# Top-2 experts on the chosen rows only, through a table in DRAM

### Which function is being tuned?

```python
def _L1_ffn_ref(x, router, experts_gate, experts_up, experts_down, shared_gate, shared_up, shared_down):
    b, s, h = x.shape                      # 16, 256, 256; experts: 8 of width 128; shared: width 256
    shared_act = silu(einsum('bsh,hd->bsd', x, shared_gate))
    shared_out = einsum('bsd,dh->bsh', shared_act * einsum('bsh,hd->bsd', x, shared_up), shared_down)
    router_probs = softmax(einsum('bsh,he->bse', x, router), axis=-1)
    topk_probs, topk_idx = jax.lax.top_k(router_probs, 2)
    coef = jnp.sum(one_hot(topk_idx, 8) * topk_probs[..., None], axis=2)
    gate = einsum('th,ehd->etd', x_flat, experts_gate)
    up = einsum('th,ehd->etd', x_flat, experts_up)
    expert_out = einsum('etd,edh->eth', silu(gate) * up, experts_down)
    routed = einsum('eth,te->th', expert_out, coef)
    return routed.reshape(b, s, h) + shared_out

x = x + _L1_ffn_ref(_layernorm(x), ...)
x = x + _L2_xattn_ref(_layernorm(x), ctx_1024, ctx_1024, mask, ...)
...
x = x + _L3_ffn_ref(_layernorm(x), ...)
return x
```

### What does the change do?

The L1 ffn stage computes the shared expert for every row as before, batch by batch. It also writes each normalised row to a table in DRAM, `slots`, once for each of its two chosen experts, at a place counted per expert (an indirect transfer of 128 rows from GpSimd, four for each batch). Then it walks the table in 39 tiles of 256 rows (`TILES`), one expert each: a tile is loaded, multiplied by the weights of its expert, whose number TensorE reads from SBUF into a register, and stored in the same place. The coefficients are computed once, at the end. The L2 attention gathers the two results of each row by indirect transfers, also from GpSimd, and VectorE adds them with their coefficients to x ahead of the layer norm. The table, 34,560 rows of 1 KB, is set to zero during the L0 ffn stage. The loops of the L2 attention on VectorE and GpSimd and those of the L1 ffn stage are unrolled. The last stage stores each batch when it is done, and the transfer behind it is gone.

```diff
+        self.SLOTS, self.CLEARS = 135 * 2 * P, 6
+        self.slots = nc.dram_tensor("slots", (self.SLOTS, D), F32, kind="Internal").ap()
+        self.slot_at, self.coef = sb("slot_at", [P, B, 2 * TB], I32), sb("coef", [P, NT, 2], F32)
+        self.picked = self.w_ffn[:, 4608:4608 + 2 * 2 * TB * D].rearrange("p (r i d) -> p r i d", r=2, i=2 * TB)
...
 def attention(core, name, prefetch):
...
+            def combine(b, p):
+                v.wait_ge(c.picked_in[p], b * 8 * CH + (2 - p) * 8 * CH)
+                for k in range(2):
+                    for t in range(TB):
+                        if k == 1:
+                            v.wait_ge(combined, upto(b, CH, t + 1))
+                        row = c.x[:, b * TB + t, :]
+                        v.scalar_tensor_tensor(row, c.picked[:, p, 2 * t + k, :], c.coef[:, b * TB + t, k:k + 1], row,
+                                               ALU.mult, ALU.add).then_inc(combined, 1)
+                apart(v, c, combined, upto(b, CH))
...
                 if exists(g):
+                    if combines:
+                        combine(g, p)
                     norm.dve_stats(v, g, p)
...
+            def gather(b, i):
+                if not combines or not exists(b):
+                    return
+                if b >= 2:
+                    g_.wait_ge(combined, CH * (b - 1))
+                at = bass.IndirectOffsetOnAxis(c.slot_at[:, b, i:i + 1], 0)
+                g_.indirect_dma_start(c.picked[:, b % 2, i, :], None, c.slots[:, :], at).then_inc(c.picked_in[b % 2], 16)
...
                 if exists(f):
                     scale(f, q, 0)
+                if combines:
+                    gather(b + 3, 0)
                 if exists(g):
                     diag(g, p)
+                if combines:
+                    gather(b + 3, 1)
                 if exists(f):
                     scale(f, q, 1)
+                if combines:
+                    gather(b + 3, 2)
...
 def moe_top2(core, name, prefetch):
...
+    TILES = 2 * B * S // ROWS + E - 1
+    R, RI = 3, 6
...
+            def load(n):
+                row[n] = sp.value_load(row_at[0:1, n:n + 1], min_val=0, max_val=c.SLOTS - ROWS)
+                since(sp, row_turned, n - RI + 1)
+                sp.dma_start(rows_in[:, n % RI, :, :], rows_of(row[n])).then_inc(rows_loaded[n % RI], 16)
+
+            def store(n):
+                sp.wait_ge(out_done, n + 1)
+                sp.dma_start(rows_of(row[n]), rows_out[:, n % R, :, :]).then_inc(rows_stored[n % R], 16)
...
+            def expert_gate_up(n):
+                e = expert[n] = pe.value_load(expert_at[0:1, n:n + 1], min_val=0, max_val=E - 1)
+                pe.wait_ge(row_lo_done, n + 1)
+                pe.wait_ge(hid_done, 2 * B)
+                since(pe, e_hid_done, n - 1)
+                for t in range(2):
+                    rows = slice(t * P, (t + 1) * P)
+                    for k in range(KC):
+                        last = split3(pe, c.ps[:, GU_BANK + n % 2, t * G2:(t + 1) * G2],
+                                      [x[:, n % 2, k, rows] for x in xt],
+                                      [w[:, k, bass.ds(e * G2, G2)] for w in gu], k == 0, k == KC - 1)
+                last.then_inc(e_banked, 1)
...
+            turn_rows(0)
+            turn_rows(1)
+            for n in range(TILES):
+                expert_gate_up(n)
+                if n + 2 < TILES:
+                    turn_rows(n + 2)
+                if n >= 1:
+                    expert_down(n - 1)
+                turn_hidden(n)
+            expert_down(TILES - 1)
...
+            for b in range(B):
+                rank(b)
+                if b >= 1:
+                    add_y(b - 1)
+                hidden(b, 0)
+                if b + 1 < B:
+                    xt_low(b + 1)
+                hidden(b, 1)
+                places(b)
+                low(b, 0)
+                low(b, 1)
+                if b < EXTRA:
+                    split(len(SHARED) + b, len(SHARED) + b + 1)
+                if b + 3 < B:
+                    stats(b + 3)
...
+            def scatter(b):
+                g.wait_ge(placed_done, PLACE * (b + 1))
+                for t in range(TB):
+                    for k in range(2):
+                        at = bass.IndirectOffsetOnAxis(slots[:, b, 2 * t + k:2 * t + k + 1], 0)
+                        g.indirect_dma_start(c.slots[:, :], at, xn[:, b % R, t, :], None).then_inc(scattered[b % R], 16)
...
 def moe_gelu(core, name, prefetch):
...
+            for b in range(B):
+                sp.wait_ge(x_done, b + 1)
+                sp.dma_start(c.io["out"][b * S:(b + 1) * S, :].rearrange("(t p) d -> p t d", p=P),
+                             c.x[:, b * TB:(b + 1) * TB, :]).then_inc(c.stored, 16)
+            sp.wait_ge(c.stored, 16 * B)
...
+def clear_slots(core, sp):
+    n = core.SLOTS // P // core.CLEARS
+    for i in range(core.CLEARS):
+        rows = core.slots[i * n * P:(i + 1) * n * P, :].rearrange("(n p) d -> p n d", p=P)
+        sp.dma_start(rows, core.zero_rows[:, :].unsqueeze(1).broadcast_to([P, n, D])).then_inc(core.slots_clear, 16)
...
-        with nc.Block() as block:
-            @block.sync
-            def _(sp):
-                sp.dma_start(io["out"].rearrange("(t p) d -> p t d", p=P), core.x[:, :, :]).then_inc(core.x_loaded, 16)
-                sp.wait_ge(core.x_loaded, 32)
```

More of the change, by code:

```diff
@@ L1215, in _ @@
             keys_low(KC, NW)
-            batches(v, step, LEAD - 1, TAIL)
+            if combines:
+                for b in range(1 - LEAD, B + TAIL):
+                    step(b, b % 2)
+            else:
+                batches(v, step, LEAD - 1, TAIL)
         @block.scalar
@@ L1362, in step @@
                     scale(f, q, 0)
+                if combines:
+                    gather(b + 3, 0)
                 if exists(g):
                     diag(g, p)
+                if combines:
+                    gather(b + 3, 1)
                 if exists(f):
                     scale(f, q, 1)
+                if combines:
+                    gather(b + 3, 2)
                 if exists(g):
                     repeat(g, p)
+                if combines:
+                    gather(b + 3, 3)
                 if exists(f):
                     scale(f, q, 2)
-            batches(g_, step, LEAD, TAIL)
+            if combines:
+                for i in range(CH):
+                    gather(0, i)
+                for b in range(-LEAD, B + TAIL):
+                    step(b, b % 2)
+            else:
+                batches(g_, step, LEAD, TAIL)
 def split_weights(v, a, raw, hi, lo, n, pieces, hi_done, split_done, chosen=None):
@@ L1396, in moe_top2 @@
     J = E + 2
[L1397 to L1401, removed]
+    G2 = 2 * F
+    GU, DN = KC * J * G2, J * D
+    W = 512
+    SHARED = (E * G2 // W, (J + E) * G2 // W, (GU + E * D) // W)
+    PIECES = [*SHARED, *(i for i in range((GU + DN) // W) if i not in SHARED)]
+    EXTRA = len(PIECES) - len(SHARED)
+    ROWS = 2 * P
+    PER_E = B * S // ROWS
+    TILES = 2 * B * S // ROWS + E - 1
+    R, RI = 3, 6
+    LOG_BANK, PRE_BANK, GU_BANK, Y_BANK = 1, 2, 3, 5
+    TURNED_BANK, OUT_BANK = 1, 5
+    CH = 2 * TB
     with ExitStack() as ctx:
@@ L1433, in moe_top2 @@
[L1433 to L1438, removed]
@@ new lines, in moe_top2 @@
+        run, bases = sb("run", [P, E]), sb("bases", [P, E])
+        st, mv, ve = sb("st", [P, 2, TB, 6]), sb("mv", [P, 2, TB, 2]), sb("ve", [P, 2, TB])
+        rstd, shift = sb("rstd", [P, 2, TB]), sb("shift", [P, 2, TB])
+        xn = sb("xn", [P, R, TB, D])
+        xt = [sb("xt_hi", [P, 2, KC, S], F32R), sb("xt_lo", [P, 2, KC, S], F32R)]
+        logit, top = sb("logit", [P, TB, E]), sb("top", [P, TB, 8])
+        top_at, top_at_f = sb("top_at", [P, TB, 8], U32), sb("top_at_f", [P, CH])
+        below, powed = sb("below", [P, NT, E + 2]), sb("powed", [P, NT, E + 2])
@@ new lines, in moe_top2 @@
+        denom, inv = sb("denom", [P, NT]), sb("inv", [P, NT])
+        one_hot, member = sb("one_hot", [P, CH, E]), sb("member", [P, TB, E], BF16)
+        place, placed, slot = sb("place", [P, TB, E]), sb("placed", [P, CH, E]), sb("slot", [P, CH])
+        slots, coef = c.slot_at, c.coef
+        gate, hid = sb("gate", [P, 2, S]), sb("hid", [P, 2, S])
+        hid_s = [sb("hid_hi", [P, 2, S], F32R), sb("hid_lo", [P, 2, S], F32R)]
+        count, filled, tiles_of = sb("count", [1, E]), sb("filled", [1, E, PER_E]), sb("tiles_of", [1, E])
@@ L1443, in moe_top2, with since, rows_of @@
+        STATS = 2 * TB + 1
+        RANK = 2 * TB + 5
+        PLACE = 5
+        TABLE = 13
+        def since(eng, s, n):
+            if n > 0:
+                eng.wait_ge(s, n)
+        def rows_of(row):
+            return c.slots[bass.ds(row, ROWS), :].rearrange("(t p) d -> p t d", p=P)
         block = ctx.enter_context(nc.Block())
@@ L1447, in _ @@
             prefetch(sp)
+            for i in range(R):
+                sp.wait_ge(scattered[i], 16 * CH * len(range(i, B, R)))
```

(183 more changed lines are left out.)

410 lines of the change are left out of this document (207 added, 203 removed).

### Where does the old version spend its time?

One profiled execution on the slowest core, in us unless ns is written; L12 is line 12 of the kernel. 1 busy time (PEld: TensorE's weight loads), 2 busy tenths in 40 slices (PEclk: granted clock), 3 DMA queues, 4 the chain that ended last, 5 costly groups with the idle time before them and its releaser, 6 DMA issues. The chain is left out here.

```text
span 2339.6 us, 45525 instructions
## 1 busy us (share of the span) xinstructions
PE 1921.6 (82%) x13714; PEld 1632.1 (70%) x13714; DVE 1702.8 (73%) x3944; ACT 1145.4 (49%) x3006; POOL 995.4 (43%) x1173
## 2 busy tenths in 40 slices
PE   3998476667888699999988999458889688878997
PEld 2776465655666499999975666358888466658997
DVE  2555899967999756556548889567777599977775
ACT  2332577755666533333326666333333366655554
POOL 0000133324666344444435556367777366642221
PEclk7999789987999899999999999769999899998998
DMA  5000000001000000000010000000000100000002
GB/s 171 1 0 16 3 0 0 0 25 44 1 0 0 18 1 1 0 0 0 0 38 1 0 0 0 19 0 1 0 0 1 36 1 0 0 0 2 0 0 73
DMA packets 27291, 26.60 MB, mean 11 GB/s; under 512 B 2545, under 2 KB 26437, under 8 KB 27205
## 3 DMA queue, kind: packets, MB, share of 16 engines
q1 hardware_dynamic: 27205, 25.54, 3.5%
HBM read 21.34 MB, written 4.19 MB: 11 GB/s over the span
## 5 line engine op out<-in xcount | busy, mean ns | idle before, releaser
L1350 POOL TENSOR_TENSOR L_prob<-L_raw,L_inv 128x512 f32<-128x512 f32 x192 | 205.1, 1068 | 289.7 <-DVE L_inv L1166 289.7
L1739 POOL TENSOR_TENSOR L1f_hid_lo<-L1f_hid,L1f_hid_hi 128x256 fp32r<-128x256 f32 x160 | 118.0, 742 | 221.2 <-ACT L1f_hid_hi L1700 221.2
L84 PE MATMUL ps<-L1f_xt_hi,L1f_w_hi 128*128 128x256 f32 x640 | 185.2, 289 | 0.3 <-DVE L1f_w_lo L1385 0.3
L1264 ACT ACTIVATE L_pt<-ps 128x512 f32<-128x512 f32 x192 | 114.8, 598 | 143.1 <-PE ps L1003 139.0
L1694 ACT ACTIVATE L1f_gate<-ps 128x256 f32<-128x256 f32 x160 | 61.6, 385 | 250.8 <-PE ps L84 250.8
L84 PE MATMUL ps<-L1f_xt_hi,L1f_w_lo 128*128 128x256 f32 x640 | 180.9, 283 | 0.0
L84 PE MATMUL ps<-L1f_xt_lo,L1f_w_hi 128*128 128x256 f32 x640 | 180.9, 283 | 0.0
L1149 DVE TENSOR_REDUCE L_neg_max<-ps 128x8 f32<-128x616 f32 x192 | 152.6, 795 | 35.0 <-PE ps L987 33.9
L1618 DVE TENSOR_TENSOR L1f_hid<-L1f_gate,ps 128x256 f32<-128x256 f32 x160 | 67.2, 420 | 140.6 <-ACT L1f_gate L1694 140.6
L84 PE MATMUL ps<-L3f_xt_hi,L3f_w_hi 128*128 128x256 f32 x512 | 149.4, 292 | 5.5 <-DVE L3f_w_lo L1385 5.5
L1971 ACT ACTIVATE L3f_act<-ps,expert_b 128x256 f32<-128x256 f32 x256 | 107.6, 471 | 91.1 <-PE ps L84 91.1
(11 more groups left out here) (346 smaller groups left out, 6785.9 us busy)
## 6 DMA issues: line engine op xcount, KB each, us to landing
x_resid<-in_x SPq DMA_DIRECT2D x1, 4096.0 KB, 17.0
out_x<-x_resid SPq DMA_DIRECT2D x1, 4096.0 KB, 13.5
w_ffn<-in_w_t SPq DMA_DIRECT2D x2, 1024.0 KB, 8.7
w_ffn<-in_expert_w SPq DMA_DIRECT2D x2, 1024.0 KB, 6.5
ctx_t<-in_ctx_t SPq DMA_DIRECT2D x1, 1232.0 KB, 5.4
L0x_hq_tok<-in_ctx SPq DMA_DIRECT2D x1, 1232.0 KB
w_att<-in_W_qv SPq DMA_DIRECT2D x1, 1024.0 KB, 5.4
w_ffn<-in_experts_gate SPq DMA_DIRECT2D x2, 512.0 KB, 4.5
```

What stands on the lines that cost most here:

```text
L84: last = pe.matmul(out, lhs[a], rhs[b], start=start and i == 0, stop=stop and i == 2)
L1264: a.activation(pt[:, m, :, t * P:(t + 1) * P], c.ps[:, PT_BANK + n % 2, :].rearrange("p (i s) -> p i s", i=NP), ACT.Copy).then_inc(pt_done, 1)
L1350: g_.tensor_tensor(prob[:, n, 0:HC * C64].rearrange("p (h s) -> p h s", s=C64), src[:, :, 0:C64], by.broadcast_to([P, HC, C64]), ALU.mult)
L1739: g.tensor_tensor(hid_s[1][:, r, :], hid[:, r, :], hid_s[0][:, r, :].bitcast(F32), ALU.subtract).then_inc(hid_lo_done, 1)
```

### How long did it take before?

| what | us |
|---|---|
| time before, median of 3 runs (2340.88 to 2345.25) | 2343.36 |
| the profiled execution's own time | 2341.45 |
| its span in the trace | 2339.6 |
| TensorE matmul busy | 1921.6 (82%) |
| VectorE busy | 1702.8 (73%) |
| ScalarE busy | 1145.4 (49%) |
| GpSimd busy | 995.4 (43%) |

### Did it help?

New time over old: 0.9646, so faster.

The kernel took 2259.67 us (median of 4 runs, 2256.72 to 2261.12) against 2342.12 us before (median of 4): 0.9646 of the time, 95% interval 0.9629 to 0.9663. The profiled execution has a span of 2256.5 us against 2339.6 us before, 83.1 us less.

What follows compares the result with a forecast made beforehand. TensorE was taken to pace the top-2 expert stage, with VectorE setting the shared part's end after the change. 2343 - 105 + 42 + 5 - 10 = 2275 us, 8 times in 10 between 2205 and 2350.

Steps and rivals of the forecast that it cites:

- its three main terms: Whole kernel: L1 ffn stage 105 us less, L2 attention 42 us more, last store 10 us less.
- The size of that gain: L1 ffn stage (top-2 experts): 310 us in place of 415 us, 105 us less.
- The step that failed: Shared part of the L1 ffn: VectorE, no longer TensorE, sets the end, 9.5 us a batch, 152 us in all.
- A tile of the walk: L1 ffn walk: 18 matmuls, six transposes and a nearly hidden ScalarE and VectorE chain, 3.4 us, 133 us in all.
- The rest of the stage: L1 ffn stage: a start, a hand-over through DRAM and an end, 25 us.
- The attention: L2 attention: four additions on VectorE and four gathers on GpSimd lengthen a batch by 2.6 us, 42 us in all.
- the hand-over: Counted beside the L2 attention's longer batches: costs 5 us more.
- The last store: End of the kernel: of the last store's 13.5 us, 10 go.
- The clearing of the table: Behind the L0 ffn stage: clearing 35 MB at 246 GB/s takes 145 us.
- The way to the other side: GpSimd held 3 us per indirect transfer: shared part 14 us a batch, attention 21.5, kernel about 2398 us; slower overall 0.18.

### Why was the prediction right, and where its terms were off?

The kernel became faster because the stage of the top-2 experts lost 127.8 us with the work of experts that nobody chose; the attention gave 55.8 us of it back, and the last store gained 11.7 us. The forecast of 2275 us for a measured 2259.67 us had the right sign, and the signs of its three main terms held; two sizes and two of its reasons did not. That the total came within 15 us is in part luck: the gain was put 23 us too low and the loss in the attention 9 us too low, and the two errors partly cancel.

**What made the kernel faster.** The stage of the top-2 experts went from 410.8 to 282.9 us, 127.8 us less, and that is more than the whole gain of 83 us. It is the work of the experts that nobody chose. With nothing but the matmuls of seven experts cut in the kernel before, the kernel took 2258.4 us, 85 us less; with those experts' steps on ScalarE, VectorE and GpSimd cut as well, 2217.4 us, 126 us less. So the matmuls, which the forecast named, are the larger part, but not all (each of the two runs was timed once, and the steps were not cut without the matmuls). TensorE was 99% busy before, yet as soon as half of its matmuls were gone a batch stopped at 19.6 us, where the 103 that stayed needed an estimated 12.4 us (103 x 0.12), held by the other engines and a granted clock of 0.86 of TensorE's full speed. The change takes that second limit away too, since the chain through ScalarE and VectorE now runs twice a batch for the shared expert and once for each of 39 tiles, in place of ten times a batch.

**The size of that gain, forecast 105 us.** The step that failed was that in the shared part VectorE, and no longer TensorE, would set the pace, at 9.5 us a batch. Most batches took 7.02 us, with TensorE 94% busy and VectorE 88%: the many small operations of VectorE were counted with waits between them, but followed each other about every 0.2 us or less, so the 16 batches come to 112 us and not 152. TensorE's busy 6.6 us of such a batch are more than the 36 wide matmuls that were counted, some 4.3 us at 0.12 us each; routing and transposes make up the rest. A tile of the walk was forecast at 3.4 us and took 3.48, 136 us in all. The rest of the stage (start, slower batches, hand-over, end) was put at 25 us and took 35. The stage before was taken as 415 us and was 410.8.

**The attention, forecast 42 us for longer batches and 5 us for the hand-over, measured 55.8.** The reason given for the 42 us was two-fold, additions on VectorE and gathers on GpSimd. The first holds: with gathers and additions both left out the stage fell back to 287.5 us, and the additions alone make 50.1 us of the kernel's time (2255.4 us with them, 2205.3 us without, no gathers in either). The second does not: with the gathers left out the kernel took 2255.4 us, 4 us less than with them, hardly more than the scatter of the runs; the stage lost 5.2 us, 4.7 of them ahead of its first maximum, which is about the 5 us that the hand-over was to cost. Two sizes were missed inside the first: four additions take 2.53 us and not 1.7 us while GpSimd scales probabilities beside them, and the wait that they cause TensorE (2.4 us a batch for the normalised rows) is followed, in every second batch of the run without gathers, by some 3 us at half the clock, which make that batch 1.5 us longer.

On the longer additions the Trainium skill, "SBUF — State Buffer", section "Who interferes with whom", says that a VectorE instruction with two inputs in SBUF contends with a GpSimd instruction that reads SBUF, and that the later one waits for the other to finish. The addition has two such inputs, x and the gathered row, and the trace agrees, four additions taking 1.67 us alone and 2.53 us beside GpSimd. With the additions cut to 8 columns the waiting is plain: one that started 0.07 us behind a product of GpSimd took 1.02 us and ended 0.02 us behind it, where four took 0.63 us with GpSimd idle.

**The last store, forecast 10 us, measured 11.7.** The end came 2.9 us after the last addition in place of 14.6 us.

**The clearing of the table, put at 145 us behind the L0 ffn stage.** It is hidden as forecast, and faster: the DMA engines move 376 GB/s from 240 to 330 us where 246 GB/s were assumed, and the L1 ffn stage starts at 797.2 us against 797.1 us before.

**The way to the other side, 2398 us (its own terms add up to about 2393).** It needed an indirect transfer that holds GpSimd for 3 us. One holds it for about 1 us, with 0.3 us to the next, in the timeline of GpSimd after the change:

```profile
852.39 1.29 POOL L1977 DMA_INDIRECT slots<-L1f_xn,slot_at  x1 [0.64 <-DVE slot_at L1745]
853.99 0.96 POOL L1977 DMA_INDIRECT slots<-L1f_xn,slot_at  x1 [0.30 <-issue]
```

### What carries over to other kernels?

Work that an engine saves is worth what the next limit of its stage allows: before counting on it, ask what each of the other engines does for the same item, and whether the change takes that away too. An addition put on an engine that is 89% busy can cost more than its own time where another engine waits behind it: here 3.3 us a batch for 1.7 us of additions, because they are longer beside GpSimd's products, and because in some batches the wait is followed by a slow TensorE clock. Price the parts by leaving each out, and both: leaving out the gathers that looked dear on GpSimd brought 4 us, leaving out the plain additions as well another 50 us.

### What did the runs show of the hardware that was not expected?

A float32 matmul with 8 columns stands as far from the next as one with 256, where the trace lists a weight load of 128x128 for each; in bf16, with such a load each as well, it does not. TensorE's timeline of the kernel after, two matmuls of bf16 that count the rows of each expert, two routing matmuls and two of the shared expert:

```profile
850.30 0.17 PE L1581 MATMUL ps<-L1f_member,L1f_every 128*128 128x8 bf16 x1
850.33 0.17 PE L1582 MATMUL ps<-L1f_member,L1f_earlier 128*128 128x8 bf16 x1
...
851.20 0.25 PE L84 MATMUL ps<-L1f_r_hi,L1f_xt_lo 128*128 128x8 f32 x1
851.31 0.25 PE L84 MATMUL ps<-L1f_r_hi,L1f_xt_hi 128*128 128x8 f32 x1
...
853.66 0.28 PE L84 MATMUL ps<-L1f_w_hi,L1f_hid_hi 128*128 128x256 f32 x1
853.78 0.28 PE L84 MATMUL ps<-L1f_w_lo,L1f_hid_hi 128*128 128x256 f32 x1
```

In float32 it is 0.11 us against 0.12 us, in bf16 0.03 us. The 12 routing matmuls of a batch, with the rows as weights and 8 columns of the router, take 1.3 us of its 7.0 us. The Trainium skill, "TensorE: Matmul & The Clock Gate", section "LDWEIGHTS (loading the stationary operand)", gives a weight load as the number of weight columns divided by 1.2, in ns; for 128 columns that is an estimate of 107 ns. The spacing of 0.11 us of the float32 matmuls agrees with it; that of 0.03 us of the bf16 ones, with 128 weight columns too, does not, and there the measurement decides.
